# A graph network kernel: shorter 1/sqrt, other places for stores and dense steps, messages centred later

**Profiler page.** One profiled execution on the slowest core, in us unless ns is written; L12 is line 12 of the kernel. 1 busy time (PEld: TensorE's weight loads), 2 busy tenths in 40 slices (PEclk: granted clock), 3 DMA queues, 4 the chain that ended last, 5 costly groups with the idle time before them and its releaser, 6 DMA issues. The chain is left out here.

```text
span 1604.3 us, 32021 instructions
## 1 busy us (share of the span) xinstructions
PE 1090.9 (68%) x6462; PEld 824.0 (51%) x6462; DVE 1183.6 (74%) x4072; ACT 731.8 (46%) x1573; POOL 1184.9 (74%) x1190
## 2 busy tenths in 40 slices
PE   0214666878787877777787787637677777767773
PEld 0103455666666766666666666524444444444442
DVE  7677777788777777777777777766777777777773
ACT  2003444565554555555455555414444444444441
POOL 7777775767777777777777777547777777777775
PEclk9999999999998999999999889958988888898886
DMA  7985444333333333333333333221111111111110
GB/s 176 369 324 153 145 139 127 92 95 96 90 98 87 89 91 94 86 91 93 87 90 93 91 86 97 70 61 38 37 37 36 36 36 36 36 35 37 34 29 18
DMA packets 130389, 146.74 MB, mean 91 GB/s; under 512 B 77397, under 2 KB 80098, under 8 KB 130119
## 3 DMA queue, kind: packets, MB, share of 16 engines
q1 hardware_dynamic: 78128, 77.98, 16.2%
q0 software_dynamic: 37632, 41.31, 11.7%
q10 hardware_dynamic: 14486, 25.90, 4.2%
HBM read 65.11 MB, written 80.48 MB: 91 GB/s over the span
## 5 line engine op out<-in xcount | busy, mean ns | idle before, releaser
L455 POOL DMA_INDIRECT prop_sums<-sm,sum_at x196 | 196.3, 1001 | 91.9 <-issue 53.3
L451 POOL DMA_INDIRECT xg<-edge_rows,edge_at x196 | 188.5, 962 | 72.3 <-issue 71.3
L451 POOL DMA_INDIRECT xg<-in_x_dram,src_at x196 | 195.7, 999 | 60.0 <-issue 58.8
L451 POOL DMA_INDIRECT y_all<-in_x_dram,dst_i x196 | 193.5, 987 | 59.6 <-issue 59.6
L574 PE MATMUL p_t<-x1t,wt 128*128 128x512 f32 x196 | 111.4, 650 | 95.1 <-ACT x1t L768 95.1
L459 POOL DMA_INDIRECT out_dram<-sm,out_at x100 | 102.1, 1021 | 34.4 <-issue 29.2
L451 POOL DMA_INDIRECT xg<-prop_sums,dst_at x100 | 102.0, 1020 | 33.6 <-issue 31.5
L540 PEld LDWEIGHTS p_e<-z_w,xdt 128*128 128x128 f32 x784 | 122.1, 222 | 5.5
L459 POOL DMA_INDIRECT out_dram<-vd,out_at x96 | 101.8, 1060 | 30.6 <-issue 27.4
L759 ACT ACTIVATE sqd<-p_e 128x512 f32<-128x512 f32 x98 | 58.5, 597 | 138.9 <-PE p_e L540 118.2
L540 PE MATMUL p_e<-z_w,xdt 128*128 128x128 f32 x784 | 121.8, 306 | 0.0
(11 more groups left out here) (245 smaller groups left out, 3189.1 us busy)
## 6 DMA issues: line engine op xcount, KB each, us to landing
prop_sums<-y_all SPq DMA_DIRECT2D x49, 512.0 KB, 6.1
xd<-in_x_dram SPq DMA_DIRECT2D x98, 256.0 KB
out_dram<-od ACTq DMA_DIRECT2D x98, 256.0 KB
edge_rows<-y_all SPq DMA_DIRECT2D x14, 686.0 KB, 4.2
prop_sorted<-sm SPq DMA_DIRECT2D x49, 128.0 KB
xd<-prop_sorted SPq DMA_DIRECT2D x25, 128.0 KB, 2.2
y_all<-in_x_dram,dst_i POOLq DMA_INDIRECT x196, 3.1
xg<-in_x_dram,src_at POOLq DMA_INDIRECT x196
```

Source lines behind the costliest of these rows:

```text
L451: nc.gpsimd.indirect_dma_start(to, None, table, bass.IndirectOffsetOnAxis(ap=index, axis=0))\
L455: nc.gpsimd.indirect_dma_start(table, bass.IndirectOffsetOnAxis(ap=index, axis=0), of, None)\
```

**Old kernel.**

| what | before |
|---|---|
| time, median of 3 runs | 1611.97 us (1608.58 to 1612.08) |
| profiled execution, its own time | 1606.18 us |
| span of its trace | 1604.3 us |
| GpSimd (POOL) busy | 1184.9 us, 74%, 1190 instructions |
| VectorE (DVE) busy | 1183.6 us, 74%, 4072 instructions |
| TensorE (PE) busy | 1090.9 us, 68% |
| ScalarE (ACT) busy | 731.8 us, 46% |
| mean DMA | 91 GB/s |

**Reference program.**

```python
Wh = h @ W + b                                   # layer 0; row = src, col = dst
sc = softplus(deg_coeff[0] * deg_v + deg_coeff[1])
sim = sum(Wh[row] * Wh[col]) / max(|Wh[row]| * |Wh[col]|, EPS)
base = adj_v * sc * (row != col)
prop_pos = segment_sum((base * relu(sim))[:, None] * Wh[col], row)
prop_neg = segment_sum((base * -relu(-sim))[:, None] * Wh[col], row)
layer0 = scale * (coeff[0] * prop_pos + coeff[1] * prop_neg + coeff[2] * Wh)
x = layernorm(x + layer0)

h = silu(concat(x[row], x[col], edge_feat) @ We1.T + be1)      # layer 1
m = silu(h @ We2.T + be2)
agg = segment_sum(m, row)
layer1 = silu(concat(x, agg) @ Wn1.T + bn1) @ Wn2.T + bn2
x = layernorm(x + layer1)
```

**Change tried.** The 1/sqrt takes 8 operations in place of 11, with other constants. The stores of the last 8 pieces of edge rows go behind the early loads 3, 6, 8, 11, 14, 16, 19 and 21 in place of 2, 5, ... 23. GpSimd gathers the source rows of groups 0 and 1 before it waits for these stores, those of group 1 no longer in their own turn. The 79 dense steps after the early ones are spread evenly over the 49 group turns (one or two each), and the five turns after the last group have none that does work. The product that made centred messages (`wc_w`) is gone: messages take the plain `Wh`, and the product that turns the sums back multiplies by a centring matrix in place of the identity.

```diff
-    STEPS = ((0, 1), (2,), (3, 4), (5,))
-    EARLY = CHUNKS - (GROUPS // 4 * 6 + sum(len(STEPS[r]) for r in range(GROUPS % 4)))
+    EARLY = 24
+    MORE_STEPS = CHUNKS - EARLY + LAG
+    STEPS = [tuple(range(i * MORE_STEPS // GROUPS, (i + 1) * MORE_STEPS // GROUPS)) if i < GROUPS
+             else (MORE_STEPS + i - GROUPS,) for i in range(GROUPS + LAG)]
...
-            for n in range(ROUNDS - EARLY // 3):
+            LOADS_FIRST = (3, 6, 8, 11, 14, 16, 19, 21)
+            for n in range(ROUNDS - len(LOADS_FIRST)):
                 store_rows(n)
...
                 load(k, c)
-                if n % 3 == 2:
-                    store_rows(ROUNDS - EARLY // 3 + n // 3)
+                if n in LOADS_FIRST:
+                    store_rows(ROUNDS - len(LOADS_FIRST) + LOADS_FIRST.index(n))
...
-                    for j, t in enumerate(tiles(i)):
-                        gather(xg[q][:, j, ROW:ROW + F], x, src_at[:, t:t + 1], a_xg[q])
+                    for n in range(i, i + 2 if i == 0 else i if i == 1 else i + 1):
+                        for j, t in enumerate(tiles(n)):
+                            gather(xg[n % 2][:, j, ROW:ROW + F], x, src_at[:, t:t + 1], a_xg[n % 2])
...
-                    wait(pe, a_whc, i)
+                    wait(pe, a_wh, i)
...
-                    rows_in_psum(p_s, ROW_C, G)
-                    for j in range(G):
-                        last_mm = mm(p_s[:, j * F:(j + 1) * F], xt[0][:, j * P:(j + 1) * P], wc_w[:, :], start=False,
...
-                    wait(pe, a_whc, least(i + 1, GROUPS))
+                    wait(pe, a_sum, i - 2)
                     for j in range(G):
-                        last_mm = tr(p_s[:, (G + j) * F:(G + j + 1) * F], run[q][:, j * P:(j + 1) * P],
-                                     ident[0:F, 0:F])
+                        last_mm = mm(p_s[:, (G + j) * F:(G + j + 1) * F], run[q][:, j * P:(j + 1) * P], centre[:, :],
+                                     start=True, stop=True)
...
-                    nc.scalar.copy(wh[:, :, 0:F], p_w[:, :].rearrange("p (g f) -> p g f", g=G)[:, :, 0:F])\
+                    wait(act, a_msg, i - 1)
+                    nc.scalar.copy(wd[q][:, :, :], p_w[:, :].rearrange("p (g f) -> p g f", g=G)[:, :, 0:F])\
                         .then_inc(a_wh, 1)
-                    wait(act, a_msg, i - 1)
-                    nc.scalar.copy(whc[q][:, :, :].rearrange("p g f -> p (g f)"), p_s[:, 0:G * F]).then_inc(a_whc, 1)
...
                 if k == 0:
-                    ins = TS(w.bitcast(I32), v.bitcast(I32), 1, None, ALU.logical_shift_right)
-                elif k == 1:
-                    ins = TS(y.bitcast(I32), w.bitcast(I32), -1.0, float(0x5F3759DF), ALU.mult, ALU.add)
-                elif k % 3 == 2:
+                    ins = TS(y.bitcast(I32), v.bitcast(I32), -0.5, float(0x5F3759DF), ALU.mult, ALU.add)
+                elif k in (1, 5):
                     ins = TT(w, y, y, ALU.mult)
-                elif k % 3 == 0:
-                    ins = STT(w, w, -0.5, v, ALU.mult, ALU.mult)
+                elif k == 2:
+                    ins = TT(w, w, v, ALU.mult)
+                elif k == 3:
+                    ins = STT(w, w, -3.3344078063964844, w, ALU.add, ALU.mult)
+                elif k == 4:
+                    ins = STT(y, w, 4.997385501861572, y, ALU.add, ALU.mult)
+                elif k == 6:
+                    ins = STT(w, w, -0.02647693082690239, v, ALU.mult, ALU.mult)
                 else:
-                    ins = STT(y, w, 1.5, y, ALU.add, ALU.mult)
+                    ins = STT(y, w, 0.5632793307304382, y, ALU.add, ALU.mult)
...
-            ROOT_STEPS = 11
+            ROOT_STEPS = 8
```

More of the change, by code:

```diff
@@ L40 @@
 LAG, B_LAG = 5, 9
-B_STEPS = 48
+B_STEPS = 36
 def over_groups(eng, groups, body, chain=None, per_pass=0, step=2, lag=LAG):
@@ L135, in gnn @@
         wh_w = sb("wh_w", [P, P])
-        wc_w = sb("wc_w", [P, F])
+        centre = sb("centre", [F, F])
         z_w = sb("z_w", [P, P])
@@ L202, in gnn @@
         wh = sb("wh", [P, G, 2 * F])
-        whc = [sb(f"whc{q}", [P, G, F]) for q in range(2)]
+        wd = [sb(f"wd{q}", [P, G, F]) for q in range(2)]
         sq = sb("sq", [P, G, 2 * F])
@@ L266, in gnn @@
         a_xt_ps = sem("a_xt_ps"); a_xt = sem("a_xt"); a_wh_ps = sem("a_wh_ps"); a_wh = sem("a_wh")
-        a_whc = sem("a_whc"); a_y = sem("a_y"); a_dot = sem("a_dot"); a_n2 = sem("a_n2")
+        a_y = sem("a_y"); a_dot = sem("a_dot"); a_n2 = sem("a_n2")
         a_link = sem("a_link"); a_msg = sem("a_msg"); a_msg_ps = sem("a_msg_ps"); a_links = sem("a_links")
@@ L316, in chunk_no @@
         def chunk_no(k, c, lag):
-            return k * 6 + (EARLY + c - lag)
+            return EARLY + c - lag
         def chunk_row(d):
@@ L392, in load @@
                     sp.dma_start(xd[:, :], chunk(x, chunk_row(d))).then_inc(xd_in, 16)
-            for n in range(ROUNDS - EARLY // 3):
+            LOADS_FIRST = (3, 6, 8, 11, 14, 16, 19, 21)
+            for n in range(ROUNDS - len(LOADS_FIRST)):
                 store_rows(n)
-                zero_sums(-(-GROUPS // (ROUNDS - EARLY // 3)))
+                zero_sums(-(-GROUPS // (ROUNDS - len(LOADS_FIRST))))
             for n, (k, c) in enumerate(early_steps()):
                 load(k, c)
-                if n % 3 == 2:
-                    store_rows(ROUNDS - EARLY // 3 + n // 3)
+                if n in LOADS_FIRST:
+                    store_rows(ROUNDS - len(LOADS_FIRST) + LOADS_FIRST.index(n))
             def body_a(i, r, h, k):
                 q = r % 2
-                steps = STEPS[r]
+                steps = STEPS[i]
                 load(k, steps[0])
@@ L420, in body_b @@
                                  .rearrange("(g p) f -> p g f", p=P)).then_inc(b_pl[q], 16)
-            over_groups(sp, GROUPS, body_a, step=4)
+            straight(GROUPS, body_a, 4)
             sp.wait_ge(a_lin[0], 16 * ((GROUPS + 1) // 2))
@@ L617, in body_a @@
                     for j in range(G):
-                        mm(p_w[:, j * P:(j + 1) * P], xt[0][:, j * P:(j + 1) * P], wh_w[:, :], start=False,
-                           stop=j == G - 1)
-                    rows_in_psum(p_s, ROW_C, G)
-                    for j in range(G):
-                        last_mm = mm(p_s[:, j * F:(j + 1) * F], xt[0][:, j * P:(j + 1) * P], wc_w[:, :], start=False,
+                        last_mm = mm(p_w[:, j * P:(j + 1) * P], xt[0][:, j * P:(j + 1) * P], wh_w[:, :], start=False,
                                      stop=j == G - 1)
@@ L1028, in _ @@
             ch.step(V.memset(z_w[:, :], 0.0))
-            ch.step(V.memset(wc_w[:, :], 0.0))
             ch.step(V.memset(n2_w[:, :], 0.0))
@@ L1052, in _ @@
             ch.step(STT(w2z[:, :], w2c[:, :], cs[:, 2:3], w2z[:, :], ALU.mult, ALU.add))
-            ch.mark(V.tensor_copy(wc_w[0:F, :], w2c[0:F, :]))
+            ch.mark(TS(centre[:, :], ident[0:F, 0:F], -1.0 / F, None, ALU.add))
             ch.mark(V.tensor_copy(z_w[0:F, 0:F], w2z[0:F, :]))
@@ L1172, in _ @@
                             dense_v(k, c)
+                        if n == 4:
+                            dense_var1(k, c)
                         if n == 6:
-                            dense_var1(k, c)
-                        if n == 8:
                             dense_var2(k, c)
@@ L1193, in body_a @@
                         rsqrt_step(ch, n, NE + 2 * R)
-                        if n == 4:
+                        if n == 2:
                             dense_v(k, steps[0])
@@ L1215, in body_a @@
                     ch.need(t)
-                    wait(dve, a_whc, i)
+                    wait(dve, a_wh, i)
                     wait(dve, a_msg_ps, i - 1)
-                    TT(msgl[:, :, 0:F], whc[1 - q][:, :, :], bc(sc1[:, :], F), ALU.mult).then_inc(a_msg, 1)
+                    TT(msgl[:, :, 0:F], wd[1 - q][:, :, :], bc(sc1[:, :], F), ALU.mult).then_inc(a_msg, 1)
                 two = len(steps) > 1
@@ L1226, in body_a @@
                     for j in range(G):
-                        STT(wh[:, j, F:2 * F], p_w[:, j * P + F:(j + 1) * P], 1.0, wh[:, j, 0:F], ALU.mult, ALU.mult,
+                        STT(wh[:, j, F:2 * F], p_w[:, j * P + F:(j + 1) * P], 1.0, wd[q][:, j, :], ALU.mult, ALU.mult,
                             accum_out=dot[q][:, j:j + 1]).then_inc(a_dot, 1)
@@ L1231, in body_a @@
                         rsqrt_step(ch, n, NE + 2 * R)
-                        if n == 4:
+                        if n == 2:
                             dense_v(k, steps[1])
-                        if n == 8 and live(i):
+                        if n == 5 and live(i):
                             V.tensor_reduce(n2[:, :, :].rearrange("p g h -> p (g h)"), halves(sq[:, :, :]), AXX, ALU.add)\
```

**Predicted.** GpSimd, issuing indirect transfers one after the other, was taken to set the time, so only its holes could be gained: 12, 4, 15 and 2 us, 33 us in all, giving 1579 us, range 1567 to 1594.

**Outcome.** The edit saved 2.4% of the run time.

| what | before | after |
|---|---|---|
| time, median | 1610.28 us (1606.95 to 1612.08, 4 runs) | 1570.51 us (1570.0 to 1573.29, 4 runs) |
| ratio | | 0.9757, 95% interval 0.9735 to 0.9778 |
| profiled execution, its own time | 1606.18 us | 1570.61 us |
| span of its trace | 1604.3 us | 1568.8 us |

What follows compares the result with a forecast made beforehand.

Steps and rivals of the forecast that it cites:

- The shorter root as idle time: Three operations fewer per root save some 80 us of VectorE time, nearly all turning idle in mid edge stage and last stage.
- perhaps 2 us off the drain of the last stage: Last stage: the shorter roots were to take perhaps 2 us off its drain.
- The start of the edge stage: Two GpSimd holes, before the first edge gather and before the first scatter, were to give 12 and 4 us.
- the hole of GpSimd before the first edge gather: A 12.85 us wait for the last store of edge rows; four gathers ahead and earlier stores take 12 us off.
- the one before the first scatter: A 7.03 us wait; fewer dense steps in the first three groups and shorter roots move VectorE ahead, 4 us.
- The early steps: Before the first edge gather: steps were to be shorter so the stores between them come earlier, within the 12 us.
- The end of the edge stage: Waits of 11.34, 5.91 and 9.15 us; without dense work behind the last group the last two sums come sooner, 15 us.
- The feared waits for sums in turns with two dense steps: Slower case, chance 0.03: in 30 of 49 groups GpSimd waits for sums; 1 us a group gives about 1628 us.
- The centring: The product that no longer centres messages frees TensorE and ScalarE, which do not bind; no gain counted.

**Why the prediction was right, and where its terms were off.**

The prediction was 1579 us (1567 to 1594) for a measured 1570.5, from 33 us of closed holes; 39.8 us were measured.

**The main cause.** GpSimd issues the indirect transfers one after the other and sets the time of both stages. The change took none of its work away (1184.9 us busy before, 1186.2 after) but most of the time in which it waited for others: in the two traces its idle time beyond the 0.3 us between any two transfers fell from 53.5 to 16.7 us, 36.8 us where the traces are 35.5 us apart (its busy time grew by the 1.3 us between). That it sets the pace was argued from TensorE waiting for gathered rows, and it is shown: with 49 of its 1176 transfers left out and nothing else, the kernel fell by 52 us, to 1518.2. And where all 1176 transfers are kept, hardly anything else moves the time: from the span of each of the seven such traces (1555.2 to 1604.3 us) take GpSimd's waits beyond 0.3 us and what its transfers took above 0.97 us each, and 1498.3 to 1500.4 us are left.

**The shorter root as idle time: right, with one term too small.** VectorE lost 85 us of work, and with the root of 11 operations put back alone (VectorE busy 1183.6 us again) only 16.3 us of the gain went (1586.8 us). The term of the sum that was mis-sized is the last, "perhaps 2 us off the drain of the last stage". Before the change GpSimd waited three times in that stage, the last two in the drain:

```profile
1111.82 1.02 POOL L459 DMA_INDIRECT out_dram<-sm,out_at  x1 [2.27 <-DVE sm L1315]
...
1586.07 0.98 POOL L459 DMA_INDIRECT out_dram<-vd,out_at  x1 [1.67 <-DVE vd L1315]
...
1593.21 0.98 POOL L459 DMA_INDIRECT out_dram<-sm,out_at  x1 [2.31 <-DVE sm L1315]
```

Beyond the 0.3 us between any two transfers these are 5.3 us, 3.4 of them in the drain; after the change there are none. With the long root put back alone they are 9.0 us (the longest 2.95, 1.89 and 2.46 us, all in the drain) and the stage takes 10.1 us longer; with everything but the centring put back they are 8.0 us, and in none of the five traces with the short root is there any. The root stands in the chain of the last groups, behind which GpSimd has no other transfer to issue.

**The start of the edge stage: a little less than said, and reasons partly wrong.** I took 12 us for the hole of GpSimd before the first edge gather and 4 for the one before the first scatter; the first scatter came 12.4 us earlier, not 16. The early steps, of which I said that they would be shorter, are not: one takes 6.5 us with the long root and with the short one, and its time goes by turns between TensorE and ScalarE. The waits of TensorE in such a step after the change:

```profile
232.32 1.10 PE L579 MATMUL p_t<-x1t,wt 128*128 128x512 f32 x2 [1.09 <-ACT x1t L769]
234.51 0.38 PE L538 MATMUL p_o<-rows,ones_b 65*128 65x512 bf16 x1 [1.09 <-ACT hd L776]
...
238.86 1.10 PE L579 MATMUL p_t<-x1t,wt 128*128 128x512 f32 x2 [1.09 <-ACT x1t L769]
```

With the long root put back alone the same two waits are 1.09 us each, and the same matmul starts 239.16 - 232.62 = 6.54 us after the last one, as it does here (238.86 - 232.32). The last store came earlier (262.37 us in place of 273.53) because it stands behind load 21, not behind load 23: with the long root put back alone it starts at 262.80 us, with the old places put back and the short root kept at 274.93. And it is not the hole alone that counts: with stores and gathers put back the hole of 13.64 us came back, but the first scatter was only 6.7 us later and the kernel 4.1 us slower. The dense steps of the first turns matter more: with the old distribution of dense steps put back alone the first scatter was 9.8 us later. With the long root put back alone it was 3.2 us later. The three shares overlap, and their sum (19.7) is larger than the 12.4.

**The end of the edge stage: right, and larger than said.** Forecast 15 us, measured 19.7. With the old distribution put back alone, waits of 11.61, 5.98 and 8.90 us returned and the kernel took 1595.0 us, 24.4 more. This is the largest single part of the change.

**The middle: no waits, and yet 6.6 us slower.** The feared waits for sums in turns with two dense steps did not come: from the second group's scatter to the 45th group's GpSimd never stands longer than the 0.3 us between any two transfers. What I had taken as fixed was the length of a transfer. A transfer that begins well inside a VectorE operation on two operands in SBUF ends only some 0.8 us after that operation: 37 transfers were over 1.1 us in the middle before and 51 after, as the two engines now meet at other moments (why at these was not shown). Together such transfers took 12.0 us above 0.97 each before and 18.5 after between first scatter and 45th group; in the last stage it went the other way, from 21.6 to 16.1. That is the loss in the middle, and about half of the 10 us that the last stage won; its waits are the other half. The Trainium skill says in "SBUF — State Buffer", section "Who interferes with whom", that a VectorE instruction with two SBUF inputs contends with a GpSimd instruction that reads SBUF. The traces agree: every one of the long transfers of these stretches begins inside such an operation, and with one operand of the scan moved to PSUM the last stage fell by 13.9 us.

**The centring: nearly nothing, as said.** Alone it left the kernel at 1606.5 us against 1610.9, a ratio of 0.9976. The TensorE and ScalarE work that it saves does not bind: GpSimd's waits beyond 0.3 us are 53.8 us in that trace and 53.5 before. The 4 us between these two traces lie in the lengths of its transfers (47.7 us above 0.97 us each in place of 52.3); why they came shorter stays open.

**The sum: near, in part by luck.** The forecast closed 16 us of holes at the start, 15 at the end of the edge stage and 2 in the last stage, 33 in all; the waits that closed are 12.1, 19.3 and 5.3 us, 36.8 in all, so that too much at one place made up for too little at the two others. The lengths of the transfers, which the forecast held fixed, moved by +6.5 us in the middle and -5.5 in the last stage; that these nearly cancel is luck.

The parts undone one by one cost 16.3, 24.4 and 4.1 us, 44.8 in all for a change of 39.8: more than one part fills the same hole.

**What to carry to other kernels.**

Find the engine that has hardly any idle time with a cause, and price a change by that engine's holes: here 85 us of work less on VectorE were worth 16 us, and spreading the dense steps evenly, with none in the turns behind the last group, was worth 24. Look at the drains first, where a chain is bare: the turns behind the last group of the edge stage and the drain of the last stage gave 22.7 of the 36.8 us of waits that closed. And where an engine issues gathers and scatters without a pause, look at the length of each issue beside what the other engines do at that moment; it is not a constant.

**What the runs showed that was not expected.**

An indirect transfer that begins well inside a VectorE operation with both operands in SBUF takes up to 1.99 us in place of 0.94 to 1.02: it ends some 0.8 us after that operation does (a transfer that began at 1309.55 us inside a scan that ended at 1310.54 ended at 1311.35). Who comes first seems to count: of 28 transfers that began in the first 0.1 us of such a scan in the traces before and after, 23 took 0.94 to 1.02 us, and beside some of these the scan took 1.34 to 1.35 us in place of 1.28. The same scan with one operand in PSUM, as long as before at 1.27 us, delays none, and putting that one operand there made the kernel 13.2 us faster, to 1557.4 us. ScalarE wrote the operand in place over its own PSUM input.
